# Two stages of a graph network on one core: ScalarE's copies of the projected nodes a slot later, and the order of the attention stage's matmuls

## The chip, the core and the metric

The kernel runs on one core of a Trainium2 chip. The core has TensorE (PE), VectorE (DVE), ScalarE (ACT), GpSimd (POOL) and SyncE (SP), each with its own instruction queue; they meet only at semaphores. SyncE starts the plain transfers, GpSimd the gathers (indirect DMAs). The metric is the device time of one execution in microseconds (us), median over the runs; lower is better.

## What is computed

6250 nodes with 128 features, 200000 edges sorted by their target `dst`. Cut to what matters:

```python
# layer 0: message passing
h = relu(layernorm(x))
m = relu(concat([h[src], h[dst], edge_attr]) @ msg_W1 + msg_b1) @ msg_W2 + msg_b2
agg = segment_sum(m, dst)
u = relu(concat([h, agg]) @ upd_W1 + upd_b1) @ upd_W2 + upd_b2
x = x + layer_norm(h + u, gamma, beta)
# layer 1: attention of 4 heads of 32, with a loop on every node
h = relu(layernorm(x))
x_l, x_r = h @ W_l.T + b_l, h @ W_r.T + b_r
z = leaky_relu(x_l[src] + x_r[dst], 0.2)
e = einsum('ehc,hc->eh', z, att)
alpha = exp(e - m[dst]) / segment_sum(exp(e - m[dst]), dst)   # m: segment_max(e)
x = x + elu(segment_sum(alpha * x_l[src], dst) + bias)
```

## The kernel before, in words

Edges are worked on in 391 groups of 512, each as 4 tiles of 128 edges. Eight groups make a round, and a group's step in the round is a slot `u`, 0 to 7. Since edges are sorted by target, a group touches only a window of 32 nodes; its sums go into the columns of that window in `k.acc`. There are two stages over all groups, the MLP stage (layer 0) and the attention stage (layer 1).

Every engine's program is written out by hand as a software pipeline: in slot `u` of round `rnd`, the call `before(rnd, u, k, tail)` names the group that is k slots behind. One slot therefore works on six groups at once. The order of calls in a slot is the order in the engine's queue, and an instruction that waits holds everything behind it.

GpSimd (`gather_groups`, L1004 to L1016) does four gathers a group and little else: each fetches 128 rows of `tab_a` (MLP) or `tab_l` (attention) by `src`. One in eight groups of the MLP stage and some in attention have three; VectorE and ScalarE then pick the fourth tile's columns themselves (`pick_columns`, `choose_columns`). The first gather of a group waits until the ring's buffer is free, the other three for paces: semaphores of PE and VectorE that say how far the stage has come. In attention these are all PE's: the edge sums and the sums of group g-8 (`t_ndp`), the transposes (`t_turned`), the scores (`t_zp`) and the logits (`t_ep`).

MLP stage, slot of group g. PE transposes the edge attributes (L1682), then does the hidden layer of g-1 (L1694, L1699), the sums of g-2 (L1662), turns those of g-3 (L1671, L1673), and at the end one piece of the node work (`pe_tile`). ScalarE does its piece of the node work (`act_tile`), copies the transposed attributes (L1748), picks columns (L1750), does the relu of g-1 (`m_hid`, L1732) and copies the sums of g-2 (`m_part`, L1739). VectorE adds the gathered rows to the hidden layer (`m_pre`, L1793).

The node work takes one tile of 128 nodes a round. In slot 7 PE projects the new nodes of tile b = rnd-2 into two halves of a PSUM bank, `p_t` (`n_d`, L1331 to L1333). In slot 0 of the next round that tile is c = rnd-3. There ScalarE takes both halves out, adds the biases (L1380 into `k.acc`, L1381 into `tile_zb`) and counts up `n_zb`. PE waits for that before it writes the next tile's update into the same bank (L1312, L1313, `n_u`). This stands in a function of its own, `act_sources`, called behind the picks of slot 0. 47 tiles are done so.

Attention stage, PE's slot: transpose the weights of group g-4 (`p_turn`, `t_turned`, L2466), logits of g-2 (`p_e`, L2471), sums of g-5 (L2476 of `own_x`, L2477), scores of g-1 (`p_z`, L2496 and L2499), edge sums of g-4 (into `p_nd`, L2511), which need ScalarE's copy `a_edge` (L2530) of the transposed weights. VectorE's slot: picks (L935), `zt` = max(z, 0.2 z) of g-2 (L2615), `own_x` of g-5 (L2620, it masks the edge sums by head), the logits' minimum of g-3 (L2627), then gap, drop and the accumulators of g-5. ScalarE: `a_edge`, `a_row` = exp (L2538), `shrink`, picks, `z02` = 0.2 z (L2558), `pen`. Tiles of the trace carry the prefix `t_` in this stage and `m_` or `n_` in the other.

## Time and profile before

| | us |
|---|---|
| median of 3 runs | 4863.95 |
| lowest, highest | 4856.55, 4868.36 |
| the profiled execution, its time | 4868.36 |
| its span, first to last instruction | 4865.6 |

| engine | busy us | share of the span |
|---|---|---|
| TensorE matmul | 3546.4 | 73% |
| GpSimd | 2910.5 | 60% |
| VectorE | 2514.7 | 52% |
| ScalarE | 2249.2 | 46% |

The MLP stage takes the span up to about 2430 us, attention the rest. Mean granted TensorE clock: 0.792 of full speed. A row of the timeline gives start, duration, engine, line, operation, the tiles written and read, the count, and in brackets how long the engine was idle before it and what ended that. "remote" and "another core or an unknown queue" stand for a wait whose end no instruction of the trace explains, "issue" for idle time in which the engine waited for nothing that the profile shows. Ends of matmuls are modelled.

### The profile page before, as it was taken

To read this page: it belongs to the slowest core of one execution; us is meant where nothing else is said; L and a number is where in the kernel's file an instruction comes from. 1 tells how busy PE (TensorE), PEld (TensorE's weight loads), DVE (VectorE), ACT (ScalarE), POOL (GpSimd) and SP (SyncE) were. 2 spreads that over 40 slices of the span, in tenths; PEclk is the share of its full clock that TensorE was granted. 3 is DMA by queue.
4 is the path that set the end of the run, shared out by engine and by line. 5 is a ranking of instruction groups with operands and counts; after the bars stand their busy time and mean duration, and the time that the engine had idled before them with its cause. 6 is when DMAs were issued, how large, how long until landed. Compare 5 with 4: busy or idle time off the path is not lost.

```text
span 4865.6 us, 90325 instructions
## 1 busy us (share of the span) xinstructions
PE 3546.4 (73%) x21208; PEld 2770.5 (57%) x21208; DVE 2514.7 (52%) x12768; ACT 2249.2 (46%) x8862; POOL 2910.5 (60%) x3098
## 2 busy tenths in 40 slices
PE   4778777888777778777757767667666666766766
PEld 3666666666666666666645555555545555555554
DVE  3444444444444444444436566666565665666665
ACT  3343444444444444444335555555555555555555
POOL 5666666666666666666466656666555665566564
PEclk7676767666766776777778889898898999889888
DMA  5344444444444444444322222222222222222221
GB/s 152 112 112 116 114 113 113 114 116 116 114 116 111 114 115 114 114 118 113 87 77 73 72 71 72 72 72 70 71 71 70 72 72 71 71 72 70 74 71 46
DMA packets 361802, 450.21 MB, mean 93 GB/s; under 512 B 163461, under 2 KB 217827, under 8 KB 361263
## 3 DMA queue, kind: packets, MB, share of 16 engines
q1 hardware_dynamic: 263359, 244.49, 17.6%
q0 software_dynamic: 97504, 199.69, 16.1%
q8 instruction: 174, 2.85, 0.2%
q14 instruction: 365, 2.99, 0.2%
q10 hardware_dynamic: 400, 0.20, 0.0%
HBM read 420.79 MB, written 23.28 MB: 91 GB/s over the span
## 4 chain that ended last, share of the span: by engine, by line
another core or an unknown queue 32%; DVE 23%; PE 20%; issue 14%; ACT 6%; DVEq 4%; DMA 0%; ACTq 0%; SPq 0%; POOL 0%; POOLq 0%
PE bank L2471 4%; DVE t_zt L2615 3%; DVE lone L911 3%; PE bank L2511 3%; PE bank L1694 3%; DVE m_pre L1793 2%; DVE t_logit L2627 2%; DVEq L907 2%; DVE t_chosen L935 2%; PE bank L2477 1%; PE bank L2499 1%; ACT t_a_row L2538 1%; PE bank L2466 1%; PE bank L2476 1%
## 5 line engine op out<-in xcount | busy, mean ns | idle before, releaser
L1014 POOL DMA_INDIRECT t_ring<-tab_l,src_t x1530 | 1446.1, 945 | 983.9 <-remote 447.3
L1014 POOL DMA_INDIRECT m_ring<-tab_a,src_t x1517 | 1440.3, 949 | 921.0 <-issue 387.3
L1694 PE MATMUL bank<-w,m_attr_t 128*128 128x128 f32 x3128 | 854.2, 399 | 128.1 <-issue 100.4
L1793 DVE TENSOR_TENSOR m_pre<-bank,m_ring 128x512 f32<-128x512 f32 (+1 forms) x391 | 264.0, 675 | 1168.4 <-remote 1078.3
L2471 PE MATMUL bank<-t_zt,att_wn 128*128 128x512 f32 x782 | 495.7, 719 | 499.3 <-issue 305.7
L1694 PEld LDWEIGHTS bank<-w,m_attr_t 128*128 128x128 f32 x3128 | 717.7, 280 | 233.3 <-issue 181.0
L1732 ACT ACTIVATE m_hid<-m_pre 128x512 f32<-128x512 f32 x391 | 245.8, 629 | 938.9 <-issue 663.7
L2530 ACT ACTIVATE t_a_edge<-bank 128x512 f32<-128x512 f32 x391 | 232.5, 595 | 699.4 <-remote 620.1
L2511 PE MATMUL bank<-t_ring,t_a_edge 128*128 128x128 f32 x3060 | 487.1, 310 | 64.6 <-issue 58.4
L2511 PEld LDWEIGHTS bank<-t_ring,t_a_edge 128*128 128x128 f32 x3060 | 448.3, 225 | 81.2 <-issue 73.9
L2471 PEld LDWEIGHTS bank<-t_zt,att_wn 128*128 128x128 f32 x782 | 132.7, 213 | 582.4 <-issue 359.2
L1699 PE MATMUL bank<-m_win,m_hot_t 96*128 96x128 bf16 x1564 | 430.5, 275 | 45.2 <-issue 44.9
L1682 PE MATMUL bank<-ident,m_ring 128*128 128x128 f32 x1564 | 363.1, 360 | 100.9 <-issue 90.8
L2476 PEld LDWEIGHTS bank<-diag_w,t_t_own_x 128*128 128x128 f32 x782 | 156.1, 218 | 446.7 <-issue 234.9
L1748 ACT ACTIVATE m_attr_t<-bank 128x512 f32<-128x512 f32 x391 | 230.2, 589 | 342.3 <-remote 264.6
L1662 PE MATMUL bank<-m_hid,m_hot 128*32 128x129 f32 x3128 | 208.1, 348 | 209.6 <-ACT m_hid L1732 119.1
L1682 PEld LDWEIGHTS bank<-ident,m_ring 128*128 128x128 f32 x1564 | 274.5, 196 | 126.6 <-issue 114.0
L2538 ACT ACTIVATE t_a_row<-t_logit,t_den_max 128x512 f32<-128x512 f32 x391 | 281.2, 719 | 104.9 <-DVE t_den_max L2627 73.3
L1750 ACT ACTIVATE lone<-HT 128x1 f32 x3008 | 323.3, 195 | 10.2 <-issue 3.5
L2615 DVE TENSOR_TENSOR t_zt<-bank,t_z 128x512 f32<-128x512 f32 x391 | 266.6, 682 | 51.7 <-issue 31.1
L2646 DVE TENSOR_TENSOR t_gap<-bank,HT 128x32 f32<-128x32 f32 x391 | 74.5, 191 | 408.7 <-PE bank L2477 194.4
L911 DVE COPY lone<-HT 128x1 f32 x3008 | 277.5, 145 | 8.2 <-issue 7.5
(276 smaller groups left out, 6756.1 us busy)
## 6 DMA issues: line engine op xcount, KB each, us to landing
m_ring<-in_edge_attr_dram SPq DMA_DIRECT2D x390, 256.0 KB
t_rows<-dst_rows SPq DMA_DIRECT2D x196, 256.0 KB
m_rows<-dst_rows SPq DMA_DIRECT2D x196, 192.0 KB
t_ring<-tab_l,src_t POOLq DMA_INDIRECT x1530
m_ring<-tab_a,src_t POOLq DMA_INDIRECT x1517
lone<-tab_l SPq DMA_DIRECT2D x1408, 0.5 KB
m_win<-tab_b SPq DMA_DIRECT2D x391, 24.0 KB
t_win<-tab_r SPq DMA_DIRECT2D x391, 24.0 KB
```

The source lines that it names most:

```text
L911: last = move(k.lone[:, n % 2, first + q:first + q + 1], k.HT[:, bass.ds(rows[q], 1)])
L1014: pool.indirect_dma_start(out=r.got[u][0:rows, j, :], out_offset=None, in_=table, in_offset=bass.IndirectOffsetOnAxis(ap=k.src_t[0:rows, g ...
L1682: last = pe.transpose(p_attr[u % 2][:, j * P:(j + 1) * P], attr[u][:, j, :], k.ident[:])
L1694: pe.matmul(p_hid[q % 2][:, e], lhsT=attr_t[q % 2][:, e], rhs=k.w1[:, 2, :], start=True, stop=False)
L1699: last = pe.matmul(p_hid[q % 2][:, e], lhsT=hot_t[q % 2][0:3 * W, e], rhs=r.win[q][:], start=False, stop=True)
L1732: act.activation(hid[q % 2][:, :, 0:P], pre[q % 2][:].rearrange("p (j d) -> p j d", d=P), ACT.Relu).then_inc(s["m_h"], 1)
L1750: lambda out, col: act.activation(out, col, ACT.Copy), s["m_picked_s"])
L1793: last = dve.tensor_tensor(pre[q % 2][:, 0:some], p_hid[q % 2][:, 0:some], r.got[q].rearrange("p j d -> p (j d)")[:, 0:some], ALU.add)
L2471: pe.matmul(p_e[q % 2][:], lhsT=k.att_wn[:], rhs=zt[q % 2][:], start=True, stop=True).then_inc(s["t_ep"], 1)
L2511: last = pe.matmul(p_nd[q % 2][:, 3 * W:3 * W + P], lhsT=a_edge[q % 2][:, j, :], rhs=column(k, r, g, j), start=(j == 0), stop=(j == J - 1))
L2538: act.activation(a_row[q % 2][:], logit[q % 2][:], ACT.Exp, scale=-1.0, bias=den_max[q % 4][:, 1:2], accum_out=den_max[q % 4][:, 0:1]).the ...
L2615: dve.tensor_tensor(zt[q % 2][:], p_z[q % 2][:], z02[q % 2][:], ALU.max).then_inc(s["t_z"], 1)
```

## The change

ScalarE: the three lines of `act_sources` move into `act_tile`, from slot 0 (behind the picks) to slot 1 (behind the copy `n_hx`, before the copy of `tile_rows`); the helper goes. PE, attention: the order in a slot becomes transposes, sums, edge sums, logits, scores. VectorE, attention: `own_x` moves from behind `zt` to the head of the slot, before the picks. No instruction is added or taken away.

```diff
--- before.py
+++ after.py
@@ -1350,6 +1350,9 @@
             if u == 1 and b is not None:
                 act.activation(tile_hx, k.HT[:, cols(b)], ACT.Copy).then_inc(s["n_hx"], 1)
             if u == 1 and c is not None:
+                act.wait_ge(s["n_d"], c + 1)
+                act.activation(k.acc[:, 0, cols(c)], p_t[:, 0:P], ACT.Identity, bias=k.bl[:, 0:1])
+                act.activation(tile_zb, p_t[:, P:2 * P], ACT.Identity, bias=k.blr[:, 0:1]).then_inc(s["n_zb"], 1)
                 act.wait_ge(s["n_rows"], c + 1)
                 after(act, s["n_rout"], 16 * c)
                 act.activation(tile_r3[:, 0, :], tile_rows[:, 1, :], ACT.Copy).then_inc(s["n_hi"], 1)
@@ -1372,13 +1375,6 @@
             if u == 7 and b is not None:
                 act.wait_ge(s["n_hp"], b + 1)
                 act.activation(tile_ht, p_t[:, 0:P], ACT.Copy).then_inc(s["n_ht"], 1)
-
-        def act_sources(act, rnd, u):
-            c = tile(rnd, 3)
-            if u == 0 and c is not None:
-                act.wait_ge(s["n_d"], c + 1)
-                act.activation(k.acc[:, 0, cols(c)], p_t[:, 0:P], ACT.Identity, bias=k.bl[:, 0:1])
-                act.activation(tile_zb, p_t[:, P:2 * P], ACT.Identity, bias=k.blr[:, 0:1]).then_inc(s["n_zb"], 1)
 
         def dve_tile(dve, rnd, u):
             b, c, d = tile(rnd, 2), tile(rnd, 3), lead(rnd)
@@ -1748,7 +1744,6 @@
                         act.activation(attr_t[u % 2][:], p_attr[u % 2][:], ACT.Copy).then_inc(s["m_attr"], 1)
                         pick_columns(nc, act, k, s, g, BY_VECTOR, PICKED - BY_VECTOR,
                                      lambda out, col: act.activation(out, col, ACT.Copy), s["m_picked_s"])
-                    act_sources(act, *slot(rnd, u))
                     if tail and u == tail:
                         sums(rnd, u, tail)
                         rows(rnd, u, tail)
@@ -1759,7 +1754,6 @@
             rounds(act, k.groups, body, 2)
             for rnd, u in rest_slots(2):
                 act_tile(act, rnd, u)
-                act_sources(act, rnd, u)
             act_pair(act)
 
         def general_path_scalar(act):
@@ -2465,11 +2459,6 @@
                             e = slice(j * P, (j + 1) * P)
                             last = pe.transpose(p_turn[:, e], a_row[q % 2][:, e], k.ident[:])
                         last.then_inc(s["t_turned"], 1)
-                    if at := before(rnd, u, 2, tail):
-                        g, q = at[0] * U + at[1], at[1]
-                        hold(pe, s["t_z"], g + 1)
-                        pe.matmul(p_e[q % 2][:], lhsT=k.att_wn[:], rhs=zt[q % 2][:], start=True, stop=True
-                                  ).then_inc(s["t_ep"], 1)
                     if at := before(rnd, u, 5, tail):
                         g, q = at[0] * U + at[1], at[1]
                         hold(pe, s["t_x"], g + 1)
@@ -2477,6 +2466,20 @@
                         pe.matmul(p_nd[q % 2][:, W:3 * W], lhsT=k.same_head[:],
                                   rhs=cd[q % 2][:].rearrange("p a w -> p (a w)"), start=True, stop=True
                                   ).then_inc(s["t_ndp"], 1)
+                    if at := before(rnd, u, 4, tail):
+                        g, q = at[0] * U + at[1], at[1]
+                        hold(pe, s["t_at"], g + 1)
+                        if chosen(k, g):
+                            pe.wait_ge(r.s_rows, g // SPAN - 1)
+                        for j in range(J):
+                            last = pe.matmul(p_nd[q % 2][:, 3 * W:3 * W + P], lhsT=a_edge[q % 2][:, j, :],
+                                             rhs=column(k, r, g, j), start=(j == 0), stop=(j == J - 1))
+                        last.then_inc(s["t_ndp"], 1)
+                    if at := before(rnd, u, 2, tail):
+                        g, q = at[0] * U + at[1], at[1]
+                        hold(pe, s["t_z"], g + 1)
+                        pe.matmul(p_e[q % 2][:], lhsT=k.att_wn[:], rhs=zt[q % 2][:], start=True, stop=True
+                                  ).then_inc(s["t_ep"], 1)
                     if u == 1 and not tail and not (isinstance(rnd, int) and rnd < 3):
                         pe_turn(pe, rnd - 3)
                     if u == U + 1 and tail:
@@ -2502,15 +2505,6 @@
                             last = pe.matmul(p_z[q % 2][:, (J - 1) * P:EG], lhsT=k.ident[:], rhs=turned,
                                              start=False, stop=True)
                         last.then_inc(s["t_zp"], 1)
-                    if at := before(rnd, u, 4, tail):
-                        g, q = at[0] * U + at[1], at[1]
-                        hold(pe, s["t_at"], g + 1)
-                        if chosen(k, g):
-                            pe.wait_ge(r.s_rows, g // SPAN - 1)
-                        for j in range(J):
-                            last = pe.matmul(p_nd[q % 2][:, 3 * W:3 * W + P], lhsT=a_edge[q % 2][:, j, :],
-                                             rhs=column(k, r, g, j), start=(j == 0), stop=(j == J - 1))
-                        last.then_inc(s["t_ndp"], 1)
 
             rounds(pe, k.groups, body, 5)
             for b in range(NR - 2, k.tiles):
@@ -2602,6 +2596,11 @@
                         if u == 5:
                             dve_v(dve, rnd - 2)
                             dve_neg(dve, rnd - 2)
+                    if at := before(rnd, u, 5, tail):
+                        g, q = at[0] * U + at[1], at[1]
+                        after(dve, s["t_ndp"], 2 * g + 1)
+                        dve.tensor_tensor(own_x[:], p_nd[q % 2][:, 3 * W:3 * W + P], k.same_head[:], ALU.mult
+                                          ).then_inc(s["t_x"], 1)
                     if tail and u == U + 3:
                         dve_rec(dve, rnd - 1)
                     if rnd == 0 and u == 2:
@@ -2614,11 +2613,6 @@
                         after(dve, s["t_z02"], g + 1)
                         dve.tensor_tensor(zt[q % 2][:], p_z[q % 2][:], z02[q % 2][:], ALU.max
                                           ).then_inc(s["t_z"], 1)
-                    if at := before(rnd, u, 5, tail):
-                        g, q = at[0] * U + at[1], at[1]
-                        after(dve, s["t_ndp"], 2 * g + 1)
-                        dve.tensor_tensor(own_x[:], p_nd[q % 2][:, 3 * W:3 * W + P], k.same_head[:], ALU.mult
-                                          ).then_inc(s["t_x"], 1)
                     if at := before(rnd, u, 3, tail):
                         g, q = at[0] * U + at[1], at[1]
                         if not before(rnd, u, 2, tail):
```

ScalarE in the MLP stage, around the end of slot 0 and the start of slot 1. L1380 and L1381 before are L1354 and L1355 now, and L1732, L1739, L1748 are L1728, L1735, L1744. Before:

```order
L1380 ACTIVATE acc<-bank,bl 128x128
L1381 ACTIVATE n_tiles<-bank,blr 128x128
L1732 ACTIVATE m_hid<-m_pre 128x4x128
L1739 ACTIVATE m_part<-bank 128x129
L1351 ACTIVATE n_tiles<-HT 128x128
L1355 ACTIVATE n_r<-n_tiles 128x128
L1748 ACTIVATE m_attr_t<-bank 128x512
```

Now:

```order
L1746 ACTIVATE lone<-HT 128x1
L1728 ACTIVATE m_hid<-m_pre 128x4x128
L1735 ACTIVATE m_part<-bank 128x129
L1351 ACTIVATE n_tiles<-HT 128x128
L1354 ACTIVATE acc<-bank,bl 128x128
L1355 ACTIVATE n_tiles<-bank,blr 128x128
L1358 ACTIVATE n_r<-n_tiles 128x128
L1744 ACTIVATE m_attr_t<-bank 128x512
```

The two operations on `acc` and `n_tiles<-bank,blr` stood between the picks and `m_hid`; now they stand behind `m_hid`, `m_part` and the copy from `HT`.

PE in the attention stage, one slot. Before:

```order
L2466 MATMUL bank<-ident,t_a_row 128x128 x4
L2471 MATMUL bank<-t_zt,att_wn 128x512
L2476 MATMUL bank<-diag_w,t_t_own_x 128x32
L2477 MATMUL bank<-t_cd,same_head 128x64
L2496 MATMUL bank<-t_hot_t,t_win 128x512
L2499 MATMUL bank<-ident,t_ring 128x128 x4
L2511 MATMUL bank<-t_ring,t_a_edge 128x128 x4
```

Now (L2460 transposes, L2465 and L2466 sums, L2475 edge sums, L2481 logits, L2499 and L2502 scores):

```order
L2460 MATMUL bank<-ident,t_a_row 128x128 x4
L2465 MATMUL bank<-diag_w,t_t_own_x 128x32
L2466 MATMUL bank<-t_cd,same_head 128x64
L2475 MATMUL bank<-t_ring,t_a_edge 128x128 x4
L2481 MATMUL bank<-t_zt,att_wn 128x512
L2499 MATMUL bank<-t_hot_t,t_win 128x512
L2502 MATMUL bank<-ident,t_ring 128x128 x4
```

The logits moved from second to fourth place, the edge sums from last to third, ahead of logits and scores.

VectorE in the attention stage, the head of a slot (`L935` are the picks). Before, the last picks and what follows:

```order
L935 ISA
L935 COPY t_chosen<-X 128x1
L2615 TENSOR_TENSOR t_zt<-bank,t_z 128x512
L2620 TENSOR_TENSOR t_t_own_x<-bank,same_head 128x128
L2627 ISA t_logit,t_den_max<-bank,t_pen 128x512
L2627 ISA t_den_max 128x1
```

Now, from the head of the slot:

```order
L2602 TENSOR_TENSOR t_t_own_x<-bank,same_head 128x128
L931 TENSOR_LOAD u
L935 ISA
L935 COPY t_chosen<-X 128x1
L935 ISA
L935 COPY t_chosen<-X 128x1
L935 ISA
L935 COPY t_chosen<-X 128x1
L935 ISA
L935 COPY t_chosen<-X 128x1
L2614 TENSOR_TENSOR t_zt<-bank,t_z 128x512
L2621 ISA t_logit,t_den_max<-bank,t_pen 128x512
```

`t_t_own_x` stood behind the picks and `t_zt`; now it is ahead of both, and `t_zt` is followed by `t_logit`.

## Rows read from the trace of the kernel before

**Rows 1.** The page, the chain that ended last: share of the span by engine.

```profile
another core or an unknown queue 32%; DVE 23%; PE 20%; issue 14%; ACT 6%; DVEq 4%; DMA 0%; ACTq 0%; SPq 0%; POOL 0%; POOLq 0%
```

**Rows 2.** Waits, 2500 to 4800 us: us in total, times, longest us.

```profile
ACT t_a_edge L2530 <- remote: 606.8, 233, 4.2
...
DVE t_t_own_x L2620 <- remote: 311.6, 176, 3.9
```

**Rows 3.** Timeline, start of attention: start us, us, engine, operation.

```profile
2454.71 1.06 PE L2466 MATMUL bank<-ident,t_a_row 128*128 128x128 f32 x4
...
2464.61 0.94 POOL L1014 DMA_INDIRECT t_ring<-tab_l,src_t  x1 [0.30 <-issue]
...
2468.40 0.60 ACT L2558 ACTIVATE t_z<-bank 128x512 f32<-128x512 f32 x1 [14.88 <-remote]
...
2469.77 2.08 PE L2471 MATMUL bank<-t_zt,att_wn 128*128 128x512 f32 x2 [14.00 <-issue]
```

**Rows 4.** Timeline, attention stage, one slot in steady state.

```profile
3008.61 0.41 PE L2476 MATMUL bank<-diag_w,t_t_own_x 128*128 128x32 f32 x2 [1.04 <-issue]
...
3009.11 0.38 PE L2496 MATMUL bank<-t_hot_t,t_win 96*128 96x512 bf16 x1
...
3009.76 1.06 PE L2511 MATMUL bank<-t_ring,t_a_edge 128*128 128x128 f32 x8
...
3010.66 0.60 PE L2466 MATMUL bank<-ident,t_a_row 128*128 128x128 f32 x4
...
3012.28 0.95 POOL L1014 DMA_INDIRECT t_ring<-tab_l,src_t  x1 [0.31 <-issue]
...
3012.86 1.12 PE L2471 MATMUL bank<-t_zt,att_wn 128*128 128x512 f32 x2 [1.61 <-DVE t_zt L2615]
...
3014.37 0.60 ACT L2530 ACTIVATE t_a_edge<-bank 128x512 f32<-128x512 f32 x1 [2.10 <-remote]
...
3014.52 0.94 POOL L1014 DMA_INDIRECT t_ring<-tab_l,src_t  x1 [1.29 <-remote]
```

**Rows 5.** Windows, L1793 and L2496: us, busy (x), PEclk, DMA share, GB/s.

```profile
300.00:2300.00 2000.00, 224.07 (x332) 0.70 0.41 114
...
2500.00:4800.00 2300.00, 165.19 (x375) 61.89 (x375) 0.88 0.28 71
```

**Rows 6.** GpSimd lines, 300:2300 and 2500:4800: busy, mean ns, idle.

```profile
L1014 POOL DMA_INDIRECT m_ring<-tab_a,src_t x1288 | 1223.0, 950 | 778.0 <-remote 323.5 <-issue 315.6 <-DVE m_pre L1793 79.2
...
L1014 POOL DMA_INDIRECT t_ring<-tab_l,src_t x1467 | 1386.6, 945 | 913.9 <-remote 434.6 <-issue 348.8 <-PE bank L2499 90.1
```

**Rows 7.** Timeline, MLP stage, slots 0 and 1 of one round.

```profile
1626.66 0.36 ACT L1381 ACTIVATE n_tiles<-bank,blr 128x128 f32<-128x128 f32 x1
...
1627.17 0.46 PE L1312 MATMUL bank<-HT,u 128*128 128x128 f32 x2 [0.41 <-issue]
...
1627.69 0.60 PE L1682 MATMUL bank<-ident,m_ring 128*128 128x128 f32 x4
...
1629.05 0.22 PE L1699 MATMUL bank<-m_win,m_hot_t 96*128 96x128 bf16 x1 [0.53 <-issue]
...
1629.78 0.47 PE L1694 MATMUL bank<-w,m_attr_t 128*128 128x128 f32 x2 [0.51 <-issue]
...
1630.11 0.94 POOL L1014 DMA_INDIRECT m_ring<-tab_a,src_t  x1 [1.42 <-remote]
...
1630.75 0.22 PE L1699 MATMUL bank<-m_win,m_hot_t 96*128 96x128 bf16 x1
...
1631.56 0.30 ACT L1355 ACTIVATE n_r<-n_tiles 128x128 bf16<-128x128 f32 x1
...
1635.99 0.69 DVE L1793 TENSOR_TENSOR m_pre<-bank,m_ring 128x512 f32<-128x512 f32 x1 [3.63 <-remote]
1636.13 0.22 PE L1699 MATMUL bank<-m_win,m_hot_t 96*128 96x128 bf16 x1
...
1636.95 0.94 POOL L1014 DMA_INDIRECT m_ring<-tab_a,src_t  x1 [2.03 <-DVE m_pre L1793]
```

## What is predicted, and why

> **What bounds the kernel now.** I began with the page: no engine is full, and the largest entry of the chain is "another core or an unknown queue", 32% [rows 1]. So something is late that no instruction explains. The waits of the attention stage say for whom: ScalarE's `t_a_edge` (L2530) waits 606.8 us and VectorE's `t_own_x` (L2620) 311.6 us for "remote" [rows 2]. Both wait for nothing but a semaphore of TensorE.
>
> The start of the attention stage shows what holds them. GpSimd issues gathers back to back, one each 1.25 us (0.945 busy and 0.30 issue), the last at 2464.61. TensorE's modelled transposes end at 2455.77, then it has nothing for 14.00 us. ScalarE's `t_z` (L2558), which needs only the matmuls ahead of these transposes, starts at 2468.40, after 14.88 us of idleness and 2.85 us after the last gather ended [rows 3]. A completion of TensorE reached nobody while the gathers ran, and came when they paused. In steady state it is the same: the edge matmuls end at 3010.82, the transposes at 3011.26, the batch's last gather runs from 3012.28 to 3013.23, `t_a_edge` starts at 3014.37 after 2.10 us of idleness, and GpSimd goes on at 3014.52 [rows 4]. GpSimd itself is held by TensorE's completions, so the loop is: a batch of gathers, then a pause, in which what TensorE finished is seen.
>
> The Trainium skill (Perfetto Trace Analysis, "Tensor Engine Instruction (MATMUL, LD_WEIGHTS)") says that a matmul's end in a profile is estimated, not observed. By that rule the completions could be honest and the matmuls long. Four 128x128 transposes of 1.06 us would then have lasted over 12 us, so the trace speaks against it here. By the one reading the order of the matmuls sets the time, by the other the number of pauses does.
>
> The price of a group follows. Attention, 2500 to 4800 us: 375 groups, 2300/375 = 6.13 us each; 1467 gathers, 3.91 a group, x (0.945 + 0.30) = 4.87 us. GpSimd's idle time is 913.9 us; less the 0.30 that every gather has (440.1), 473.8 us are pauses, 1.26 a group [rows 5, 6]. A short pause has 1.29 to 1.42 us of idleness [rows 4, 7], so 1.12 at most above the usual 0.30: attention pays 1.26/1.12 = 1.13 of them a group. MLP, 300 to 2300 us: 332 groups of 6.02 us, 1288 gathers, 778.0 - 386.4 = 391.6 us of pauses, 1.18 a group [rows 5, 6].
>
> **Part 1, the MLP stage: two ScalarE operations go behind the next group's work.** They read what PE wrote at the end of a round and free that bank (`n_zb`); PE waits for it in slot 0 before L1312. Now L1381 ends at 1627.02 and L1312 starts 0.15 later, at 1627.17 [rows 7]. Moved, the two stand behind `m_hid`, `m_part` and L1351, where L1355 now starts at 1631.56. Two of 0.36 us from there end at 1632.28, and L1312 starts at 1632.43: 5.26 us late, in each of 47 rounds. If all of it counted: 47 x 5.26 = +247 us.
>
> Most of it is covered. Behind L1312 PE has one group's transposes (end 1.12 us after L1312's start) and the other's hidden matmuls, which ended at 1630.97; of these 3.80 us 1.04 are gaps, so 2.76 are work. From 1632.43 they end at 1635.2. VectorE takes that result (L1793) only at 1635.99, when the gathers pause, so that slot costs nothing. The transposes, though, now end at 1633.6, in the midst of a batch that began at 1630.11; their completion is withheld to 1635.9, and `m_attr_t` starts then. It takes 0.6, the next hidden matmuls 1.64 (2.76 less 1.12), so these end at about 1638.2, where they ended at 1636.35 before. The next batch begins at 1636.95 [rows 7]. So they end 1.3 us into it: soon enough to be seen, as now, or a pause later. The latter breaks up two groups that now share a pause, and costs that pause, 1.42 or 2.03 us less 0.30 [rows 7]: 1.4 in the middle, x 47 = 66 us. Bounds: 0 (all covered) and +247. I take half the pause, since the row lies close to the point that decides: **+33 us**.
>
> A rule of the Trainium skill weighs against this part (TensorE: Matmul & The Clock Gate, "Why this matters for your kernels": idle stretches between bursts cost the engine its high clock). The row: the granted clock is 0.70 in the MLP stage and 0.88 in attention [rows 5], and L2471 takes 2.08 us behind the 14 us of idleness, 1.12 in steady state [rows 3, 4]. By this rule the 2.76 us behind L1312 become up to 5.5 and end at 1637.9, 1.9 us behind L1793's present start, which gives +90 us. I keep it for the upper end.
>
> VectorE's `hold` on `n_zb` (L1407) stands behind L1401, which needs L1312 and so comes later than `n_zb` in any case: nothing.
>
> **Part 2, the attention stage: PE's order.** No instruction is added; each slot's five blocks are reordered. Now: transpose (g-4), logits (g-2), sums (g-5), scores (g-1), edge sums (g-4). After: transpose, sums, edge sums, logits, scores. VectorE's `t_own_x` moves ahead of the picks and `t_zt`. What it changes by the rows:
> - `t_own_x` needs the previous slot's edge sums, which end where the transposes begin (3010.82 and 3010.66). After, logits (1.12) and scores (0.65, from 3009.11 to 3009.76) lie between as well [rows 4]. The wait that is now 311.6 us finds its answer earlier. It now stands ahead of the picks, `t_zt` and `t_logit` in VectorE's queue, so if it does wait, these wait behind it.
> - The edge sums need `t_a_edge` (0.60 us), which needs the transposes. Now logits, sums and scores cover it; after, only the sums do, 0.50 us from 3008.61 to 3009.11 [rows 4]. Within a batch of gathers this is withheld, and PE stops there and holds logits and scores back. That is the new wait, and it puts a stop where PE would otherwise go on to the logits.
> - Behind a pause everything is released at once: `t_own_x`, `t_a_edge`, `t_z`. ScalarE's two operations (0.6 each), edge sums 1.06, logits 1.12 and scores 0.65 end 4.0 us after it, and four gathers with their pause last 6.1. So a group still gets done in each batch, with 2 us to spare; with PE at 1.2 GHz, twice 2.83, it would be 6.9, an overrun of 0.8.
>
> So the stage should keep one pause a group, and no group should take two or a long one. At one short pause a group costs 4.87 + 1.12 = 5.99 us against 6.13. x 391 groups: **-56 us**. Bounds: no pause at all, -1.26 x 391 = -493 us; a second pause in each group, +1.12 x 391 = +438 us. I take the value at the row of one short pause, since each part of the loop needs one pause and only one.
>
> **Sum.** The profiled execution took 4868.4 us (span 4865.6 and 2.8 around it), the slowest of three runs, 4.4 above their median. 4868.4 + 33 - 56 = **4845 us**, -0.4% against the median of 4863.95.
>
> **Rivals.**
> - A, the slower side: the reordering keeps PE at the edge sums. In each slot where the transposes end inside a batch, logits and scores wait for the pause, and the 0.14 us a group is not won; part 1 costs its whole shared pause. 4868 + 66 = 4934; with part 1 at half, 4901. It decides as soon as part 2 gives less than 33 us. For it: `t_a_edge` is already the longest wait (606.8 us). Against: these waits are idle time that today costs the same pause. I name 4908, near the lower of the two.
> - B, nothing: the number of pauses is GpSimd's affair, both parts vanish or cancel; 4864 within 14.6. For it: 1.18 and 1.26 us a group in two stages with different work. Against: L1312's row shows a wait that grows by 5 us, and something must answer it.
> - C, more: with edge sums and transposes seen earlier, attention comes to share a pause between two groups once in a round of eight: another 49 x 1.4 = -69 us, 4776.
>
> **How the numbers follow.** Forecast 0.42, A 0.27, B 0.18, C 0.13. About 0.3%, 14.6 us, is what a measurement of this kernel can tell. Faster by more than that (under 4849): two thirds of the forecast's own spread, all of C and a little else, 0.45. Within: 0.24. Slower: A and the tail of part 1 with the low clock, 0.31. Range 4765 to 4915; the forecast's own is 4815 to 4870.
>
> **What would show it.** In the MLP stage L1312's counterpart starts some 5 us later after the previous group's transposes, and its idle time before it grows from 0.41 us [rows 7] to about 5. In attention the "remote" wait of `t_own_x` falls well under 311.6 us, PE gets a wait at the edge sums for `t_a_edge`, and GpSimd's pauses fall from 1.26 us a group to 1.12 while the gathers' own 0.945 stays. The forecast is wrong if attention's 6.13 us a group does not fall, or if the MLP's 6.02 rises by over 0.2.

## The result: slower by 1.6%, where faster by 0.4% was forecast

The changed kernel takes 4937.66 us (median of 4 runs, 4930.82 to 4942.16), against 4860.25 us for the kernel before (4 runs beside it). The ratio is 1.0162, with a 95% interval from 1.0144 to 1.0179. That is 77 us more, and it lies outside the range 4765 to 4915. The profiled execution of the changed kernel took 4941.37 us.

Where the time went is read from two marks that both traces have, VectorE's last `m_pre` (end of the MLP stage) and its last `t_zt` (end of attention):

| | before, us | after, us | more by |
|---|---|---|---|
| last `m_pre` starts | 2421.9 | 2481.2 | 59.3 |
| last `t_zt` starts | 4845.6 | 4920.3 | 74.7 |
| so between the two | 2423.7 | 2439.1 | 15.4 |

Part 1 (MLP, forecast +33) cost 59 us and part 2 (attention, forecast -56) cost 15.

### The profile page after: what moved, and what is told of

The parts are those of the page before. It is cut to its first block, busy times and chain, and to the rows that moved or that the text cites. A ratio compares the mean times of both kernels' runs of the same rounds, so it can differ in the third digit from the quotient of the medians.

```text
span 4938.8 us, 90325 instructions
## 1 busy us (share of the span) xinstructions
PE 3470.2 (70%) x21208; PEld 2756.0 (56%) x21208; DVE 2492.4 (50%) x12768; ACT 2281.2 (46%) x8862; POOL 2918.5 (59%) x3098
## 4 chain that ended last, share of the span: by engine, by line
issue 25%; DVE 23%; another core or an unknown queue 20%; PE 17%; ACT 10%; DVEq 3%; ACTq 1%; DMA 0%; SPq 0%
DVE t_logit L2621 3%; PE bank L2475 3%; PE bank L1690 3%; PE bank L2481 3%; DVE lone L911 2%; DVE m_pre L1787 2%; ACT t_z L2552 2%; DVE t_zt L2614 2%; ACT t_a_row L2532 2%; DVE t_chosen L935 1%; PE bank L1678 1%; PE bank L2502 1%; ACT lone L1746 1%; DVEq L907 1%
## 5 line engine op out<-in xcount | busy, mean ns | idle before, releaser
L2475 PE MATMUL bank<-t_ring,t_a_edge 128*128 128x128 f32 x3060 | 537.1, 328 | 728.5 <-ACT t_a_edge L2524 721.2
L2475 PEld LDWEIGHTS bank<-t_ring,t_a_edge 128*128 128x128 f32 x3060 | 450.3, 226 | 782.2 <-ACT t_a_edge L2524 774.4
L1690 PE MATMUL bank<-w,m_attr_t 128*128 128x128 f32 x3128 | 815.1, 390 | 89.6 <-issue 71.7
L1690 PEld LDWEIGHTS bank<-w,m_attr_t 128*128 128x128 f32 x3128 | 695.0, 273 | 175.1 <-issue 126.2
L2552 ACT ACTIVATE t_z<-bank 128x512 f32<-128x512 f32 x391 | 233.6, 597 | 1034.2 <-remote 536.6
L1728 ACT ACTIVATE m_hid<-m_pre 128x512 f32<-128x512 f32 x391 | 246.4, 630 | 810.3 <-issue 500.3
L2481 PE MATMUL bank<-t_zt,att_wn 128*128 128x512 f32 x782 | 520.2, 756 | 3.5 <-issue 3.5
L1744 ACT ACTIVATE m_attr_t<-bank 128x512 f32<-128x512 f32 x391 | 230.8, 590 | 325.7 <-issue 133.7
L1678 PE MATMUL bank<-ident,m_ring 128*128 128x128 f32 x1564 | 343.7, 358 | 32.8 <-issue 29.3
L2502 PEld LDWEIGHTS bank<-ident,t_ring 128*128 128x128 f32 x1530 | 229.9, 163 | 188.2 <-issue 164.0
L911 DVE COPY lone<-HT 128x1 f32 x3008 | 296.1, 147 | 9.9 <-issue 8.6
L2554 ACT ACTIVATE t_pen<-t_hot_t,t_big 128x512 f32<-128x512 bf16 x391 | 278.5, 712 | 0.0
L1658 PEld LDWEIGHTS bank<-m_hid,m_hot 128*32 128x32 f32 x3128 | 70.7, 121 | 365.8 <-issue 259.2
```

The costliest lines, as they stand in the source:

```text
L911: last = move(k.lone[:, n % 2, first + q:first + q + 1], k.HT[:, bass.ds(rows[q], 1)])
L1678: last = pe.transpose(p_attr[u % 2][:, j * P:(j + 1) * P], attr[u][:, j, :], k.ident[:])
L1690: pe.matmul(p_hid[q % 2][:, e], lhsT=attr_t[q % 2][:, e], rhs=k.w1[:, 2, :], start=True, stop=False)
L2475: last = pe.matmul(p_nd[q % 2][:, 3 * W:3 * W + P], lhsT=a_edge[q % 2][:, j, :], rhs=column(k, r, g, j), start=(j == 0), stop=(j == J - 1))
L2481: pe.matmul(p_e[q % 2][:], lhsT=k.att_wn[:], rhs=zt[q % 2][:], start=True, stop=True).then_inc(s["t_ep"], 1)
L2552: act.activation(z02[q % 2][:], p_z[q % 2][:], ACT.Copy, scale=SLOPE).then_inc(s["t_z02"], 1)
```

## The profile after

The chain that ended last, from the page of the changed kernel, share of the span by engine:

```profile
issue 25%; DVE 23%; another core or an unknown queue 20%; PE 17%; ACT 10%; DVEq 3%; ACTq 1%; DMA 0%; SPq 0%
```

It answers to [rows 1]: the entry without an explanation fell from 32% to 20%, and nothing was won by it.

The groups of GpSimd's gathers, 300 to 2300 us and 2500 to 4800 us, as in [rows 6] (count, busy us and mean ns, idle before):

```profile
L1014 POOL DMA_INDIRECT m_ring<-tab_a,src_t x1257 | 1199.1, 954 | 801.7 <-issue 307.2 <-remote 257.3 <-DVE m_pre L1787 109.7
...
L1014 POOL DMA_INDIRECT t_ring<-tab_l,src_t x1459 | 1380.4, 946 | 919.9 <-issue 335.5 <-remote 286.8 <-PE bank L2502 284.9
```

In the same 2000 us of the MLP stage there are 31 gathers fewer (1257 for 1288), in the 2300 us of attention 8 fewer (1459 for 1467). The gather itself costs nearly the same (954 ns for 950, and 946 for 945). So the loss is in the pauses between gathers, and the two stages differ: the MLP stage lost four times as many.

I counted the pauses over the whole stage, as distances of 1.45 us or more between the starts of two gathers (1.245 is the distance without a pause):

| | pauses | mean distance, us | sum above 1.245, us |
|---|---|---|---|
| MLP, before | 331 | 2.60 | 448 |
| MLP, after | 343 | 2.70 | 500 |
| attention, before | 422 | 2.39 | 484 |
| attention, after | 384 | 2.54 | 499 |

The sums grow by 51 and 15 us, which is 51 of the 59.3 and all of the 15.4. In attention the change did what was forecast to the number of pauses (422 became 384, about one a group, 342 of them behind exactly four gathers) and the opposite to their length.

Waits of the changed kernel, 2500 to 4800 us (us in total, times, longest us), beside [rows 2]:

```profile
PE bank L2475 <- ACT t_a_edge L2524: 690.2, 366, 20.7
...
ACT t_z L2552 <- remote: 514.3, 192, 15.6
...
POOL t_ring L1014 <- PE bank L2502: 284.9, 166, 4.8
```

`t_own_x` no longer waits for anything worth a row (1.9 us for "remote" in all), and TensorE has the new wait at the edge sums, in 366 of some 371 slots. GpSimd now waits for the scores by name 166 times (90.1 us in 56 times before).

## Part 1 seen in one round

Timeline of the changed kernel, MLP stage, slots 0 and 1 of a round, the place of [rows 7]:

```profile
1616.01 0.37 ACT L1355 ACTIVATE n_tiles<-bank,blr 128x128 f32<-128x128 f32 x1
...
1616.53 0.77 PE L1312 MATMUL bank<-HT,u 128*128 128x128 f32 x2 [5.94 <-ACT n_tiles L1355]
...
1617.51 1.06 PE L1678 MATMUL bank<-ident,m_ring 128*128 128x128 f32 x4
1618.19 0.95 POOL L1014 DMA_INDIRECT m_ring<-tab_a,src_t  x1 [0.30 <-issue]
...
1618.61 0.60 ACT L1744 ACTIVATE m_attr_t<-bank 128x512 f32<-128x512 f32 x1 [2.03 <-issue]
...
1620.71 0.31 PE L1695 MATMUL bank<-m_win,m_hot_t 96*128 96x128 bf16 x1
...
1621.06 0.69 DVE L1787 TENSOR_TENSOR m_pre<-bank,m_ring 128x512 f32<-128x512 f32 x1 [4.76 <-PE bank L1695]
...
1622.03 0.95 POOL L1014 DMA_INDIRECT m_ring<-tab_a,src_t  x1 [2.89 <-DVE m_pre L1787]
```

TensorE stands idle for 5.94 us, until L1355. What follows runs at half speed: the granted clock is 0.50 between 1616.5 and 1621 us, where it was 1.00 between 1627 and 1631 us before, the lower of its two levels (1.2 GHz) against the higher (2.4). The four transposes take 1.06 us (0.60 in [rows 7]), and from L1312 to the end of the hidden matmuls it is 1621.02 - 1616.53 = 4.49 us, where the prediction had put 2.76. Over 43 rounds the median is 4.50 us, and TensorE's idle time before L1312 is 5.70 us on average (1.11 before). The last gather began at 1618.19, and completions that were withheld came about 2.1 us after a gather's start, so at 1620.3 everything could have been seen. The matmuls ended at 1621.02. `m_pre` followed at once, named as waiting for TensorE and no longer for "remote", and GpSimd's pause grew from 2.03 to 2.89 us of idleness. At this place of the round the pause's distance above 1.245 us went from 1.71 us to 2.41 (46 and 48 times). That alone is 0.70 x 47 = 33 us.

The rule of the Trainium skill that the prediction weighed (TensorE: Matmul & The Clock Gate, "Why this matters for your kernels": idle stretches between bursts cost TensorE its clock) agrees with these rows.

The rest of the stage, by the place of the gather in its round (31 gathers, the first one belongs to slot 0), as pauses and their sum above 1.245 us:

| gathers of the round | before | after |
|---|---|---|
| 1 to 14 | 100, 150 us | 121, 163 us |
| 15 to 27 | 183, 218 us | 172, 220 us |
| 28 to 31 | 47, 80 us | 49, 117 us |

So 37 us stand at the end of the round, at the pause just shown. Another 13 us stand in its first half, and there the shared pause of which the prediction speaks was lost: before, 40 rounds opened with a batch of seven gathers, now 2 do, and GpSimd mostly pauses behind the fifth gather (37 times, 6 before) instead of the seventh (10 times, 41 before). In the whole stage batches of exactly seven fell from 44 to 6. Both sums come again in two traces of one chip, part 1 alone against part 2 alone, whose MLP stage is that of before: 114 against 75 us, and 153 against 132.

One row goes against the prediction's reading. `m_attr_t` (L1744) starts at 1618.61, 0.04 us after the transposes that it copies, while GpSimd is still in its batch. It does so in all 41 rounds between 300 and 2350 us. So a completion is not always withheld while gathers run.

## Part 2 seen in one slot

Timeline of the changed kernel, attention, the place of [rows 4]:

```profile
3071.23 0.28 DVE L2602 TENSOR_TENSOR t_t_own_x<-bank,same_head 128x128 f32<-128x128 f32 x1
...
3071.47 0.60 PE L2502 MATMUL bank<-ident,t_ring 128*128 128x128 f32 x4
...
3073.79 0.60 ACT L2552 ACTIVATE t_z<-bank 128x512 f32<-128x512 f32 x1 [2.71 <-remote]
3074.02 0.94 POOL L1014 DMA_INDIRECT t_ring<-tab_l,src_t  x1 [1.44 <-remote]
...
3074.28 0.71 ACT L2554 ACTIVATE t_pen<-t_hot_t,t_big 128x512 f32<-128x512 bf16 x1
...
3074.89 0.59 ACT L2524 ACTIVATE t_a_edge<-bank 128x512 f32<-128x512 f32 x1
...
3075.53 1.16 PE L2475 MATMUL bank<-t_ring,t_a_edge 128*128 128x128 f32 x8 [2.63 <-ACT t_a_edge L2524]
...
3076.53 1.85 PE L2481 MATMUL bank<-t_zt,att_wn 128*128 128x512 f32 x2
...
3077.77 0.94 POOL L1014 DMA_INDIRECT t_ring<-tab_l,src_t  x1 [0.30 <-issue]
...
3078.60 1.06 PE L2502 MATMUL bank<-ident,t_ring 128*128 128x128 f32 x4
```

Behind the pause ScalarE does `t_z`, `t_pen` and then `t_a_edge`, so that the edge sums begin 1.74 us after the release. TensorE has been idle for 2.63 us and does the logits in 1.85 us (1.02 at the high clock in the slot before). The scores end at 3079.66, 5.87 us after the release and 1.89 us after the last gather of the batch began. This slot still makes it. Of 367 pauses between 2500 and 4800 us, 58 are over 2.7 us from start to start. In 47 of those the scores end 2.8 us or more after the last gather's start (median of the 27 from 2.7 to 3.2 us: 2.82; of the 31 longer ones: 3.24), with logits of 1.9 us in the median, and GpSimd goes on 0.27 us after the scores. These pauses are TensorE's lateness, not a withheld completion.

The first two lines show both kinds of completion in one batch (3067.88 to 3072.58). The edge sums ended at 3070.55, 2.67 us after the batch's first gather began, and `t_own_x` runs at 3071.23, within the batch. The scores end at 3072.07, 4.19 us into it, and `t_z` starts only at 3073.79. Between 2500 and 4800 us, 251 of the 265 edge sums that ended 2.5 to 3.0 us into a batch were followed by `t_own_x` before the batch ended, and 3 of the 212 scores that ended 4.0 to 4.5 us into it by `t_z`.

## The experiments

The chips differ: the kernel before, which ran beside each set, had medians of 4802, 4863, 4878, 4799 and 4805 us in the five sets. So kernels of different sets are compared by their ratio to it.

### The parts by themselves

The kernel before with only the first of these edits (part 1), or only the second and third (part 2), cut to a line each:

```diff
-                    act_sources(act, *slot(rnd, u))     # ScalarE, slot 0; its three lines go to slot 1
...
-                    # PE: transposes, logits, sums, scores, edge sums
+                    # PE: transposes, sums, edge sums, logits, scores
...
-                    # VectorE: picks, t_zt, t_own_x
+                    # VectorE: t_own_x, picks, t_zt
```

Part 1 alone:

> Only part 1 of the change (the two ScalarE operations one slot later in the MLP stage); the attention stage is that of the kernel before. Theory 1 (the two parts add up; in the changed kernel the first m_zt of attention came 59 us later than before, so part 1 alone costs that): 4860 + 59 = 4919 us, within 12; PE idle before L1312 about 5.7 us a round (1.1 before), and after it matmuls of the next group at the low clock (L1690 0.74 instead of 0.44 us). Rival (part 1 costs only its half shared pause as predicted, and the rest came from an interaction with the attention part): 4893 us or less.

Measured: 4863.41 us against 4802.11, ratio 1.0130 (1.0114 to 1.0146), +61 us. As theory 1 has it. TensorE's idle time before L1312 was 5.43 us a round, and from L1312 to the end of the hidden matmuls 4.50 us in the median.

Part 2 alone:

> Only part 2 of the change (TensorE's order and own_x in attention); the MLP stage is that of before. Theory 1: the attention part costs the 15 us by which the changed kernel's attention stage was longer: 4875 us, within 10; about 385 pauses of GpSimd in attention of mean 2.54 us from start to start (422 of 2.39 before). Rival (the parts interact, attention alone gains the one-pause-a-group price): 4804 us.

Measured: 4830.99 us, ratio 1.0057 (1.0044 to 1.0071), +29 us, with 382 pauses of 2.53 us mean. More than the 15 us of the whole change's trace, though clearly a loss and no gain. Traces are a rough measure here: the execution traced for part 2 was the slowest of its six (4841.08 us), and its attention took 2428.9 us where part 1 alone, with the old order on the same chip, took 2385.3. The two ratios add up to 1.0187, the whole is 1.0162 (1.0144 to 1.0179): the parts add up within their intervals. The rival of an interaction falls.

### The two halves of part 2

TensorE's order alone (the second of those edits without the third), `own_x` left behind the picks and `t_zt`:

> TensorE's new order in attention alone, own_x stays behind the picks and t_zt on VectorE; MLP as before. Theory 1 (own_x is needed early because the sums now stand ahead of edge sums, logits and scores): own_x then waits behind t_zt, which starts only when GpSimd pauses; the sums, and with them edge sums, logits and scores, begin about 0.5 us later behind each pause than in the whole change, more scores end too late for the next pause, and the time is 20 to 60 us above part 2 whole: 4895 to 4935 us. Rival (own_x's place is worth nothing, TensorE's order is all of part 2): as part 2 whole, 4875 within 10.

Measured: ratio 1.0335 (1.0304 to 1.0366), +161 us, which is 132 us above part 2 whole, where 20 to 60 were expected. And `own_x` alone at the head of the slot, TensorE's order as before:

> own_x alone moved to the head of VectorE's slot, TensorE's order as before; MLP as before. Theory 1 (own_x then waits for edge sums that TensorE does last in the slot, whose completion comes only when GpSimd pauses, and t_zt, which ran inside the batch of gathers, stands behind it, so logits move behind the pause too): slower, 4880 to 4960 us, with long waits of t_own_x for a remote release. Rival (own_x at the head finds its answer early and frees VectorE): 4840 to 4860 us.

Measured: ratio 1.0439 (1.0405 to 1.0473), +197 us, beyond the upper end of what was expected. The two halves cost 161 and 197 us alone and 29 together. The waits of the first, 2500 to 4800 us:

```profile
ACT t_z L2558 <- PE bank L2508: 780.9, 319, 3.5
...
PE bank L2471 <- DVE t_t_own_x L2620: 644.7, 354, 2.8
...
POOL t_ring L1014 <- PE bank L2508: 614.1, 318, 4.3
```

This is a closed ring: the scores (L2508) release `t_z`, that `t_zt`, behind it `t_own_x`, that the sums (L2471), and with them edge sums, logits and scores. GpSimd waits for the scores by name in 318 pauses, and 100 of 354 pauses between 2500 and 4800 us are over 3.0 us. The waits of the second:

```profile
PE bank L2471 <- DVE t_zt L2620: 663.1, 273, 6.0
POOL t_ring L1014 <- PE bank L2499: 422.2, 202, 4.2
...
DVE t_t_own_x L2608 <- remote: 234.9, 71, 4.3
```

`t_own_x` waits for a completion, and `t_zt`, queued behind it, makes the logits (L2471) late.

### `t_pen` out of the way

```diff
                     if at := before(rnd, u, 1, tail):
                         g, q = at[0] * U + at[1], at[1]
+                        after(act, s["t_masks"], g + 1)
+                        act.activation(pen[q % 4][:], ...).then_inc(s["t_pen"], 1)
                         after(act, s["t_zp"], g + 1)
                         act.activation(z02[q % 2][:], ...).then_inc(s["t_z02"], 1)
-                        act.activation(pen[q % 4][:], ...).then_inc(s["t_pen"], 1)
```

> Part 2 alone (attention's new order, 1.0057 of before), with ScalarE's t_pen put ahead of t_z: it needs no matmul, so it can run while the gathers run, and no longer stands for 0.5 us between the release of the scores and t_a_edge. Theory 1 (part 2 costs time because behind each pause t_z, t_pen, t_a_edge, edge sums, logits and scores follow one another, and at the low clock the scores end too late for the next pause): the edge sums begin 0.5 us earlier behind the pause, most pauses over 2.7 us from start to start go (56 in part 2 alone, about 0.9 too long each), and the time is 0.990 to 1.000 of before. Rival (TensorE's wait at the edge sums costs by itself, whatever ScalarE does): within 0.3% of 1.0057.

Measured: ratio 1.0609 (1.0584 to 1.0633). Neither theory had this. The timeline of this kernel, 3107 to 3124 us:

```profile
3112.05 0.95 POOL L1014 DMA_INDIRECT t_ring<-tab_l,src_t  x1 [0.30 <-issue]
3113.30 0.94 POOL L1014 DMA_INDIRECT t_ring<-tab_l,src_t  x1 [0.30 <-issue]
3114.55 0.95 POOL L1014 DMA_INDIRECT t_ring<-tab_l,src_t  x1 [0.31 <-issue]
3117.24 0.60 ACT L2530 ACTIVATE t_a_edge<-bank 128x512 f32<-128x512 f32 x1 [5.18 <-remote]
3117.47 0.95 POOL L1014 DMA_INDIRECT t_ring<-tab_l,src_t  x1 [1.98 <-remote]
...
3117.89 1.65 PE L2481 MATMUL bank<-t_ring,t_a_edge 128*128 128x128 f32 x6 [6.43 <-ACT t_a_edge L2530]
...
3123.22 0.94 POOL L1014 DMA_INDIRECT t_ring<-tab_l,src_t  x1 [4.80 <-PE bank L2508]
```

With `t_pen` gone, the scores of a slot can end early enough in the batch to be seen, and GpSimd then goes on without a pause: seven gathers in a row up to 3114.55. In the second half of that batch `t_a_edge` waits 5.18 us for a completion and TensorE 6.43 us for `t_a_edge`. After one more gather GpSimd waits 4.80 us for scores that TensorE is only now beginning to work towards.

In the 58 batches of exactly seven the first scores end 3.58 us after the batch's first gather began (median); in part 2 alone, where four gathers are the rule, it is 4.19 us. Between 2500 and 4800 us there were 75 batches of seven or more (6 in part 2 alone). The pauses that follow are 3.07 us from start to start, and the next ones 4.74. After single gathers (77) the pause is 5.42. So here a saved pause is paid back twice, one pause later. (In the MLP stage of the kernel before batches of seven do no such harm: the pauses behind them are 2.97 and then 2.44 us.)

The same kernel with fillers for TensorE (as below):

> Part 2 with t_pen ahead of t_z (1.061 of before), and the two 128x384 matmuls ahead of TensorE's wait for t_a_edge. Theory 1 (t_pen ahead lets GpSimd run batches of 7 and 8 gathers, in which TensorE gets nothing for over 6 us, falls to the low clock, and then makes GpSimd wait 3.5 us and more; the clock is the larger share): 0.995 to 1.02. Rival (the length of the batches alone costs it, the clock is a side effect): 1.04 to 1.065.

Measured: 1.0470 (1.0455 to 1.0485), still 63 batches of seven or more. The rival holds for most of it: 1.4 points of the 6.1 went with the fillers, the rest is the length of the batches.

### The clock

Fillers are matmuls whose result is overwritten, placed where TensorE would wait. Part 1 with eight of them ahead of the wait for `n_zb`:

```diff
             if u == 0 and b is not None:
+                if rnd < 46:
+                    for _ in range(8):
+                        pe.matmul(p_attr[1][:, 0:3 * P], lhsT=k.ident[:], rhs=k.w1[:]..., start=True, stop=True)
                 hold(pe, s["m_agg"], summed(b))
                 hold(pe, s["n_zb"], b)
```

> Part 1 alone (1.013 of before), and ahead of the wait for n_zb in slot 0 TensorE does eight 128x384 matmuls into a bank that is free there and whose content is overwritten, some 3.4 us of its 5.7 us of idleness a round. Theory 1 (the larger share of part 1's 59 us is the low clock behind that idleness: in the changed kernel the group's transposes and hidden matmuls took 4.4 us behind L1312, at the high clock 2.8): the matmuls behind L1312 keep the high clock, and the cost falls to 0 to 30 us: 1.000 to 1.007. Rival (only the late start counts, 5 us of held work, whatever the clock): 1.010 to 1.016, as part 1 alone, or more for the added work.

Measured: 1.0070 (1.0057 to 1.0084), at the upper edge of theory 1's figure. Its timeline at the same place (L1316 is L1312, L1791 is `m_pre`):

```profile
1599.88 0.46 PE L1316 MATMUL bank<-HT,u 128*128 128x128 f32 x2 [0.30 <-ACT n_tiles L1359]
...
1600.40 0.60 PE L1682 MATMUL bank<-ident,m_ring 128*128 128x128 f32 x4
...
1602.06 0.22 PE L1699 MATMUL bank<-m_win,m_hot_t 96*128 96x128 bf16 x1
...
1603.49 0.60 ACT L1748 ACTIVATE m_attr_t<-bank 128x512 f32<-128x512 f32 x1 [3.55 <-remote]
1603.61 0.69 DVE L1791 TENSOR_TENSOR m_pre<-bank,m_ring 128x512 f32<-128x512 f32 x1 [3.95 <-PE bank L1699]
...
1604.58 0.95 POOL L1014 DMA_INDIRECT m_ring<-tab_a,src_t  x1 [2.09 <-DVE m_pre L1791]
```

The eight fillers took 5.41 us in this round and not the 3.4 expected, and so filled the whole wait; L1316 still starts 0.15 us after ScalarE's L1359 ended (1599.73), as without them. It is just as late behind ScalarE, but the hidden matmuls end 2.40 us after it (4.50 without fillers, medians), `m_pre` starts 1.3 us after they ended, and GpSimd's idle time is 2.09 us, nearly the 2.03 of before. The fillers took back 0.6 of the 1.3 points. That is their net effect and not the clock's alone, for they changed one thing more: behind TensorE's work without an idle stretch the completion of the transposes (L1682) is withheld, and `m_attr_t` (L1748) starts 2.55 us after them in the median, where it was 0.04 without fillers.

Part 1 with the waiting work moved out of the way instead: L1312 and L1313 behind the hidden matmuls of slot 1.

```diff
                         last.then_inc(s["m_hp"], 1)
+                    pe_update(pe, *slot(rnd, u))     # the lines of L1312, L1313 with their waits, at u == 1
...
-            if u == 0 and b is not None:
-                hold(pe, s["m_agg"], summed(b))
-                hold(pe, s["n_zb"], b)
-                pe.matmul(p_t[:, 0:P], lhsT=k.u1[:, 0, :], rhs=k.HT[:, cols(b)], start=True, stop=False)
```

> Part 1 alone, and TensorE's update matmuls (L1312, L1313) moved from the end of slot 0 to slot 1, behind the hidden matmuls: nothing of groups' work is queued behind the wait for n_zb any more. Theory 1 (all of part 1's cost comes through TensorE's queue: late start and low clock): it goes, 0.995 to 1.004. Rival (the cost is ScalarE's, whose two operations now hold back the copy m_attr_t and n_r in slot 1 by 0.7 us): 1.008 or more.

Measured: 1.0027 (1.0016 to 1.0037). 1.0 of the 1.3 points went with what is queued behind the wait. The rest, 0.27%, is located but not explained. The pauses behind gathers 28 to 31 are down to 68 us; those behind gathers 1 to 14 sum to 166 us, against 145 in the kernel with `t_pen` out of the way, whose MLP stage is that of before, on the same chip. Batches of seven are 9 against 44. What breaks them may be ScalarE's later `m_attr_t`, which no run took apart.

Part 2 with two fillers a slot, ahead of the wait for `t_a_edge`:

```diff
+                    if at := before(rnd, u, 1, tail):
+                        for _ in range(2):
+                            pe.matmul(p_z[at[1] % 2][:, 0:3 * P], lhsT=k.ident[:], rhs=k.w1[:]..., start=True, stop=True)
                     if at := before(rnd, u, 4, tail):
                         g, q = at[0] * U + at[1], at[1]
                         hold(pe, s["t_at"], g + 1)
```

> Part 2 alone (1.0057 of before), and TensorE does two 128x384 matmuls into a bank that is free there ahead of its wait for t_a_edge, where it sits idle 636 us in 370 times; what they write is overwritten by the scores. Theory 1 (the waits at the edge sums let the clock fall, and at the low clock the scores end too late for the pause: 58 pauses over 2.7 us from start to start in the changed kernel): the granted clock of attention rises from 0.85 to 0.90 or more, these pauses fall under 25, and the time is 0.990 to 1.001 of before. Rival (the wait for t_a_edge costs by its length, whatever the clock): 1.004 to 1.012.

Measured: 0.9956 (0.9943 to 0.9968), faster than the kernel before. Windows of part 2 alone (first row) and of this run (second row), TensorE, 2500 to 4800 us (us, busy, granted clock, DMA share, GB/s):

```profile
2500.00:4800.00 2300.00, 1641.74 (x8713) 0.85 0.27 71
```

```profile
2500.00:4800.00 2300.00, 1848.22 (x10264) 1.00 0.27 72
```

The clock goes from 0.85 to 1.00. Pauses over 3.0 us from start to start fall from 54 to 5 and the mean from 2.53 to 2.47 us; of those over 2.7, 38 are left and not under 25. So part 2's order is worth about half a percent once TensorE keeps its clock.

The same fillers in the kernel before, ahead of its wait for `t_zt`:

```diff
+                    if at := before(rnd, u, 1, tail):
+                        for _ in range(2): ...
                     if at := before(rnd, u, 2, tail):
                         g, q = at[0] * U + at[1], at[1]
                         hold(pe, s["t_z"], g + 1)
```

> The kernel before with the same two matmuls in attention, ahead of TensorE's wait for t_zt at the logits, where it sits idle most (469 us in 298 times). Theory 1: if the low clock costs time in the kernel before as well (granted 0.88 in attention), 0.990 to 0.998 of before; if GpSimd's batches and pauses set its time alone, 0.998 to 1.006.

Measured: 1.0031 (1.0019 to 1.0042), slightly slower, with the clock at 0.96. The higher clock brought nothing there; the fillers are only in the way.

The whole change with both kinds of fillers:

> The whole change with both fillers: two 128x384 matmuls ahead of the wait for t_a_edge in attention, eight ahead of the wait for n_zb once a round in the MLP stage. Theory 1 (the two parts are separate and the low clock behind TensorE's idle stretches is half of part 1's cost and all of part 2's): 0.9956 and 1.007 add up to 1.0026, within 0.999 to 1.006. Rival (the parts interact or the fillers do not help together): 1.010 or more, near the 1.0162 of the change.

Measured: 1.0006 (0.9997 to 1.0015), 4800.19 us against 4799.12. Theory 1. Windows of TensorE, 300 to 2300 and 2500 to 4800 us:

```profile
300.00:2300.00 2000.00, 1591.71 (x10791) 0.80 0.39 115
2500.00:4800.00 2300.00, 1878.22 (x10468) 1.00 0.26 72
```

The 1.62% goes though every instruction of the change stays in its place, once TensorE is kept at work: 115 GB/s in the MLP stage (111 in the changed kernel), 72 in attention (71). It is a balance, not the end of the cost. Against traces of the same chip the MLP stage is still 24 us longer than in part 2 alone (last `m_pre` at 2415.2 us, against 2391.0), and attention 27 us shorter than in part 1 alone (2358.8 against 2385.3 us from there to the last `t_zt`).

Part 2 with its fillers, and one filler a slot in the MLP stage, which is otherwise that of before:

```diff
+                    if not tail and 0 < rnd < 47:
+                        pe.matmul(p_attr[(u + 1) % 2][:, 0:3 * P], lhsT=k.ident[:], rhs=k.w1[:]..., start=True, stop=True)
                     if tail and u == tail:
                         pe_pair_ahead(pe)
```

> The fastest version so far (part 2 with its two filler matmuls, MLP stage as before: 0.9956 of before), and in the MLP stage one 128x384 matmul more in each slot ahead of TensorE's sums (L1662), where it waits for m_hid. Theory 1 (without part 1 the MLP stage is set by gathers and their pauses; TensorE's clock, 0.70 to 0.72 there, is not its bound): 0.992 to 1.000. Rival (the low clock costs time in the MLP stage of before too): 0.980 to 0.992.

Measured: 0.9945 (0.9928 to 0.9962), with the MLP stage's clock at 0.82 instead of 0.71. That cannot be told from 0.9956, so the rival of a loss by the low clock in the MLP stage of before finds no support.

### The withheld completions

The prediction's reading of the pauses was put to a test of its own. Attention's gathers replaced by plain transfers:

```diff
+            if table is k.tab_l:
+                pool.dma_start(r.got[u][0:rows, j, :], table[g * P % 4096:g * P % 4096 + rows, :]).then_inc(r.s_got[u], 16)
+                continue
             pool.indirect_dma_start(...)
```

> The kernel before with attention's gathers replaced by plain transfers of 128 consecutive rows of the same table into the same buffers, issued by GpSimd at the same places with the same waits (its values are not the edges' rows). Theory (completions of TensorE are withheld while GpSimd issues gathers, since each gather's list of rows is written by GpSimd): without these lists the waits for a remote release of t_a_edge (606.8 us) and t_t_own_x (311.6 us) go, ScalarE follows the transposes within 0.5 us, and attention's 6.14 us a group falls under 5.2 us. Rival (the modelled ends of matmuls are wrong and TensorE is simply slow): attention stays within 0.3 us of 6.1 us a group and the waits stay.

Measured, one run: 4306.12 us, where the kernel before has a median of 4863 us on that chip, and 4.75 us a group in attention. Its longest waits there, 2500 to 4200 us:

```profile
POOL t_ring L1015 <- PE bank L2502: 845.7, 335, 3.9
...
PE bank L2474 <- DVE t_zt L2618: 433.0, 357, 1.9
...
ACT t_a_edge L2533 <- PE bank L2469: 1.0, 1, 1.0
```

No "remote" wait is left in the list, and `t_a_edge` waited 1.0 us in all, where it had waited 606.8 us for "remote" alone [rows 2]. ScalarE follows the matmuls' modelled ends, so these are good. It is the gathers that keep TensorE's completions back. What in a gather does it stays open: in the kernel before the last packet of the gathers' queue ends 1.26 us after the last gather's end (median of attention's pauses), at the time at which the withheld completions come, so their transfers are as much suspected as their issue. The granted clock is 1.00.

The same with part 2's order:

> Part 2 alone with attention's gathers replaced by plain transfers of 128 consecutive rows, as in the run of the kernel before that took 4306 us that way (its values are not the edges' rows). Theory 1 (the new order costs and gains only through the withheld completions and the clock behind them): without gathers both orders are alike or the new one loses a little, because TensorE then waits for ScalarE's t_a_edge right behind the transposes: 4280 to 4400 us. Rival (the new order is better by itself and only the gathers hide it): under 4250 us.

Measured, one run: 4227.35 us. The rival is right: without gathers the new order is better, by 79 us between two single runs on two chips, whose medians for the kernel before are 4863 and 4878 us. From the last `m_pre` to the last `t_zt` it is 1774 against 1860 us.

Three memsets behind each group's gathers, in attention, in the kernel before:

```diff
+        if table is k.tab_l:
+            for n in range(3):
+                pool.wait_ge(k.both["t_pad"], 3 * g + n)
+                pool.memset(k.gen_base[:], 0.0).then_inc(k.both["t_pad"], 1)
```

> The kernel before, and in attention GpSimd does three memsets of 128x197 behind each group's gathers, about 1.0 us a group, 391 groups: some 400 us of added work on the engine that issues the gathers. Theory 1 (TensorE's completions arrive in a pause of the gathers, and each group needs one pause of 1.2 us in which GpSimd waits anyway): the memsets lie in the pause, completions arrive while they run, and the time grows by less than 100 us (1.00 to 1.02). Rival (GpSimd's waits in attention are for TensorE's real progress, and its pauses stand elsewhere than behind the fourth gather): the added work is added in full or half, 200 to 400 us, 1.04 to 1.08.

Measured: 1.0065 (1.0047 to 1.0083), +29 us by the medians. The lines of GpSimd, 2500 to 4800 us:

```profile
L1014 POOL DMA_INDIRECT t_ring<-tab_l,src_t x1446 | 1369.1, 947 | 590.1 <-issue 324.5 <-remote 158.0 <-PE bank L2503 78.4
L1020 POOL MEMSET gen_base<- 128x197 f32 x1108 | 298.9, 270 | 42.8
```

The memsets take 298.9 us in this window, and the idle time before the gathers falls from 913.9 us [rows 6] to 590.1. Added work of some 3 x 0.27 x 391 = 317 us costs 29. So the pause is time in which GpSimd waits for others, and it hardly matters that it does something else in it.

Does another instruction end the withholding? One small memset behind each group's gathers, and one behind every gather, both on part 2 with its fillers:

```diff
+        if table is k.tab_l:
+            pool.wait_ge(k.both["t_pad"], g)
+            pool.memset(k.gen_base[:, 0:1], 0.0).then_inc(k.both["t_pad"], 1)
```

> Part 2 with the two matmuls ahead of its wait for t_a_edge (0.9956 of before), and behind each group's gathers in attention GpSimd does one memset of 128x1, about 0.1 us. Theory 1 (what brings the withheld completions is about 1.2 us without a gather, whatever GpSimd does meanwhile): nothing changes, 0.993 to 0.999. Rival (an instruction of GpSimd that is no gather, behind the last gather, brings them sooner: where it did memsets there, t_a_edge followed 0.34 us after a gather's end instead of 1.05 to 1.2): each group's pause shortens by up to 0.8 us, 0.94 to 0.985.

> As the run with one memset of 128x1 behind each group's gathers, but one behind every gather of attention, 1530 of them. Theory 1 (only time without a gather counts): the memsets fit into the 0.30 us between gathers, 0.993 to 1.003. Rival (any other instruction of GpSimd lets completions through): completions arrive within the batch, waits for a remote release nearly vanish, under 0.97.

Measured: 0.9966 (0.9955 to 0.9978) and 0.9965 (0.9954 to 0.9977). Nothing changes: a memset does not end the withholding; what brings these completions is time without a gather. Over these kernels "remote" waits of VectorE and ScalarE end 1.1 to 1.3 us after the last gather's end in the median (1.27 in the kernel before, 1.21 in the changed one, 1.13 and 1.16 with the small memsets).

## Why the prediction was wrong

- **What bounds the kernel:** right. The plain transfers show that gathers withhold completions, the memsets that GpSimd's pauses are waits for others. Its sentence "A completion of TensorE reached nobody while the gathers ran" is too strong as a rule: completions of matmuls shortly behind an idle stretch of TensorE came through in the midst of a batch (`m_attr_t` in all 41 rounds, `t_own_x` in 251 of 265 slots).
- **L1312 about 5 us late:** right (5.26 forecast; idle time before it 5.94 us in the round shown, 5.70 on average, 1.11 before).
- **What hides that (failed):** "from 1632.43 they end at 1635.2" took 2.76 us from rows in which TensorE had come from work. Behind 5.7 us of idleness the same matmuls took 4.5 us. The prediction named the low clock, priced it at +90 us with 5.5 us for these matmuls, and kept it for the upper end instead of taking it as the likeliest. What it priced instead was `m_attr_t`, withheld to the next pause, and through it the pause that two groups share. `m_attr_t` was not withheld (0.04 us), yet the shared pause was lost (batches of seven: 44 to 6), and that half of the round costs 13 us, in the same-chip traces 21, where +33 was put. The 37 us at the pause that the prediction took for covered are the larger part. Forecast +33, measured +59 to +61; that this part's sign is right owes something to luck. With fillers it was 1.0070 instead of 1.0130, without the queued work 1.0027.
- **One pause a group in attention:** right in number, 384 for 391 groups.
- **Price of a pause 1.12 us (failed):** this is the step that turned the sign. The distances above 1.245 us were 1.30 us on average. The prediction counted 4.0 us of work behind the pause against a batch of 6.1 and found 2 us to spare. It had ScalarE's two operations of 0.6 ahead of the edge sums, but not `t_pen` between them, which brings it to 1.74 us; taking `t_pen` away did not bring the gain back (1.0609), so this half of the miss is shown in the row alone. And it reckoned that TensorE would be at the high clock; this half is shown by a run, the fillers. The edge wait that it forecast, and found (690 us), is itself what lowers the clock. The sequence took 5.87 us in the slot shown, where the clock fell midway, and about 6.8 us in the slots with pauses of 2.7 to 3.2 us (0.23 from the release to the batch's first gather, three distances of 1.25, and 2.82). The sentence "with PE at 1.2 GHz, twice 2.83, it would be 6.9, an overrun of 0.8" was right and was given no weight in the sum. Forecast -56, measured +15 in the whole and +29 alone, and with fillers the gain is there in part: 0.9956.
- **The rivals:** A had the place right (TensorE at the edge sums, no gain in attention) and part 1 too cheap; it named 4908. C, shared pauses as a gain, went the other way where it occurred: batches of seven or more gathers are followed by pauses of 4.74 us.
- **What would show it:** L1312's start, the end of `t_own_x`'s "remote" wait and the new wait at the edge sums came as written; the fall of GpSimd's pauses to 1.12 us did not.

Left open are the last 0.27% of part 1 and what breaks the batches of seven, why part 2 cost 15 us in one trace and 29 in its own runs, what in a gather withholds completions, and what lets some of them through.

## What to carry to other kernels

When a change puts a new wait ahead of TensorE's work, price that work at the duration that it has behind an idle stretch of that length, which the trace usually shows somewhere, and add it to the sum, not to the range. When a shared resource has to stop for others to be seen, count both how many stops there are and what must be done by the end of each; one stop fewer is no gain if the next is longer. A reordering that loses by the clock can be rescued by matmuls that nobody reads, but only where the engine would wait anyway: the same fillers cost 0.3% where it did not matter.

## What the runs showed of the hardware

- While GpSimd issues gathers each 1.245 us, most of TensorE's completions do not reach the other engines; they come about 1.1 to 1.3 us after the last gather's end. With plain transfers issued by the same engine to the same buffers this is gone: 537 ns of GpSimd each (945 for a gather), and attention at 4.75 us a group instead of 6.13.
- Some completions pass while gathers run. In the changed kernel those of transposes right behind 5.7 us of TensorE's idleness were acted on after 0.04 us, in 41 of 41 rounds; with fillers in that idle stretch it took 2.55 us, and in 39 of 42 rounds the batch was over.
- Two 128x384 matmuls a slot, 569.5 us in all for some 375 slots or 0.76 us each, took the granted clock of attention from 0.85 to 1.00. Eight of them once a round took that of the MLP stage from 0.72 to 0.80.
- `own_x` at the head of the slot or TensorE's new order each cost 3 to 4% alone, and 0.6% together.
